# A two-direction selective scan on eight cores: SyncE's order of loads, a third count buffer, later products on ScalarE

### Which function is being tuned?

```python
x1 = einsum('ij,bcj->bci', spiral_eye, x).transpose(0, 2, 1)      # 2 x 4096 x 256
m1 = mamba(layernorm(x1), m1_...)
m2 = mamba(layernorm(flip(x1, axis=1)), m2_...)
out1 = einsum('ij,bcj->bci', despiral_eye, m1.transpose(0, 2, 1))
out2 = einsum('ij,bcj->bci', despiral_r_eye, m2.transpose(0, 2, 1))
out = einsum('oc,bchw->bohw', conv_w, concatenate([out1, out2], axis=1)) + conv_b

def mamba(u, ...):                       # 512 channels, 16 states, dt rank 16
    x, z = split(u @ in_proj)
    x = silu(causal_conv_of_4_taps(x) + conv_b)
    dt, Bs, Cs = split(x @ x_proj)
    delta = softplus(dt @ dt_w + dt_b);  A = -exp(A_log)
    h[t] = h[t-1] * exp(delta[t] * A) + (delta[t] * x[t]) * Bs[t]
    y[t] = sum over states of h[t] * Cs[t]
    return ((y + x * D) * silu(z)) @ out_proj
```

### What does the change do?

Five things change together.

- SyncE's loop issues, in iteration g, the B rows of step g, then pieces of matrices, then the C rows of step g-1 (before: B rows and C rows of step g, then pieces).
- Counted pieces have three buffers and are requested three steps after the count that frees the buffer (before: two, four steps). The first load into each buffer waits for the find that last used it.
- The space comes from `delta`, the step sizes: the lower two channel blocks have one buffer for all units, the upper two keep two. ScalarE waits for the readers of the lower blocks before it overwrites them.
- ScalarE takes the products of a step at other places: after its third and fourth exponential (before: second and fourth). The products of steps 10 and 15 of a unit are taken in the following step, after its first two exponentials.
- Transposes of gathered tiles are all made in step 12 (before: half in 15); `normalise` comes after the fourth exponential (before: second), `count` after the second (before: third); the last `silu_z` one step later.

```diff
-FIND_RING, COUNT_RING = PIECES, 2
+FIND_RING, COUNT_RING = PIECES, 3
-EARLY_RING = 16
+EARLY_RING = FIND_RING + COUNT_RING + 10
...
-GRAB = (0, 1, 0, 9)
+LATE_STEPS = (10, 15)
+
+GRAB = (0, 0, 1, 9)
+GRAB_LATE = (1, 9, 0, 0)
...
-TURN_AT = {i: (i // TC - 2) * STEPS_PER_UNIT + (12, 12, 15, 15)[i % TC] for i in range(EARLY_TILES, NT)}
+TURN_AT = {i: (i // TC - 2) * STEPS_PER_UNIT + 12 for i in range(EARLY_TILES, NT)}
...
-FIND_RELOAD, COUNT_RELOAD = 3, 4
+FIND_RELOAD, COUNT_RELOAD = 3, 3
...
-        self.delta = [c.take(KI * T).rearrange("p (k n) -> p k n", k=KI) for _ in range(2)]
+        self.delta_low = c.take(KH * T).rearrange("p (k n) -> p k n", k=KH)
+        self.delta_high = [c.take(KH * T).rearrange("p (k n) -> p k n", k=KH) for _ in range(2)]
...
-            for o in range(EARLY_TILES):
-                if slot_of(PIECES * o) == FIND_RING:
-                    queue.wait_ge(made, index["f", o] + 1)
+            o = max(q for q in range(PIECES * EARLY_TILES) if slot_of(q) == FIND_RING + p)
+            queue.wait_ge(made, index["f", o // PIECES] + 1)
...
+        def load_c(g):
+            n, s = divmod(g, STEPS_PER_UNIT)
+            first = DS + 2 * (s % PAIRS)
             if g >= C_RING:
                 sp.wait_ge(hc_pool, g - C_RING + 1)
                 sp.wait_ge(hc_vector, vector_times_c(g - C_RING, BLOCKS))
...
+        for g in range(UNITS * STEPS_PER_UNIT):
+            load_b(g)
             if not again:
                 for i in range(EARLY_TILES, NEYE - 1):
                     if FIND_AT[i] + FIND_RELOAD == g:
...
                 p = COUNT_AT.get(g - COUNT_RELOAD)
                 if p is not None and p + COUNT_RING < NEYE * PIECES:
                     load_count(sp, p + COUNT_RING)
+            if g:
+                load_c(g - 1)
+        load_c(UNITS * STEPS_PER_UNIT - 1)
...
-                if n >= 2:
+                if n and j < KH:
+
+                    act.wait_ge(u_ready, HALVES * (n - 1) + 1)
+                    act.wait_ge(da_ready, BLOCKS * (STEPS_PER_UNIT * (n - 1) + PAIRS))
+                elif n >= 2:
                     act.wait_ge(u_ready, HALVES * (n - 1))
...
+        late = []
         for n in range(UNITS):
             front = n + 1 < UNITS
             for s in range(STEPS_PER_UNIT):
                 todo = plan.step(n, s)
+                if s in LATE_STEPS:
+                    late, todo = todo, late
...
+                    for _ in range(GRAB_LATE[b]):
+                        if not late or s in LATE_STEPS:
+                            break
+                        p = late.pop(0)
+                        take(*p)
+                        after(*p)
...
-                    if b == 1 and not again:
+                    if b == 3 and not again:
                         for i in range(EARLY_TILES, NT):
                             if FIND_AT[i] + NORM_LATER == g:
                                 normalise(i)
-                    if b == 2 and not again and g in COUNT_AT:
+                    if b == 1 and not again and g in COUNT_AT:
                         count(COUNT_AT[g])
...
-                if not front and s in (SILU_AFTER, SILU_AFTER + 5):
+                if not front and s in (SILU_AFTER, SILU_AFTER + 6):
```

More of the change, by code:

```diff
@@ L386, in scan_phase @@
     ident, hb, x_in, x_pre, xs, zs = lay.ident, lay.hb, lay.x_in, lay.x_pre, lay.xs, lay.zs
-    delta, u, y_tok, yg, res, proj, state = lay.delta, lay.u, lay.y_tok, lay.yg, lay.res, lay.proj, lay.state
+    u, y_tok, yg, res, proj, state = lay.u, lay.y_tok, lay.yg, lay.res, lay.proj, lay.state
     b_bc, c_bc, a_neg = lay.b_bc, lay.c_bc, lay.a_neg
@@ L428, in saves, with delta_half, delta @@
         return sum(2 if vector_blocks(o) == BLOCKS - 2 else 3 for o in range(g + 1))
+    def delta_half(n, half):
+        return lay.delta_high[n % 2] if half else lay.delta_low
+    def delta(n, j):
+        return delta_half(n, j // KH)[:, j % KH]
     def state_of(g, b):
@@ L492, in sync_program, with load_b @@
                 sp.dma_start(x_in[b], xt_scr[b].rearrange("p (k n) -> p k n", k=KD)).then_inc(x_ld[b], 16)
-        for g in range(UNITS * STEPS_PER_UNIT):
+        def load_b(g):
             n, s = divmod(g, STEPS_PER_UNIT)
@@ L504, in sync_program @@
                 sp.wait_ge(hc_vector, vector_times_c(g - C_RING, BLOCKS))
-            sp.dma_start(c_bc[g % C_RING], bc_scr[n, DS + first:DS + first + 2].rearrange("(o s) t -> o (s t)", o=1)
+            sp.dma_start(c_bc[g % C_RING], bc_scr[n, first:first + 2].rearrange("(o s) t -> o (s t)", o=1)
                          .to_broadcast([P, 2 * T])).then_inc(c_ld[g % C_RING], 16)
+        for g in range(UNITS * STEPS_PER_UNIT):
+            load_b(g)
             if not again:
@@ L642, in tensor_program @@
                 for b in range(BLOCKS):
-                    for _ in range((LATE_MAKE if s in (10, 15) else MAKE)[b]):
+                    for _ in range((LATE_MAKE if s in LATE_STEPS else MAKE)[b]):
                         if todo:
@@ L717, in take @@
                 j = int(kind[1])
-                if n >= 2:
+                if n and j < KH:
+                    act.wait_ge(u_ready, HALVES * (n - 1) + 1)
+                    act.wait_ge(da_ready, BLOCKS * (STEPS_PER_UNIT * (n - 1) + PAIRS))
+                elif n >= 2:
                     act.wait_ge(u_ready, HALVES * (n - 1))
-                a = nc.scalar.activation(delta[n % 2][:, j], bank, ACT.Relu, scale=-1.0,
+                a = nc.scalar.activation(delta(n, j), bank, ACT.Relu, scale=-1.0,
                                          bias=lay.clip_dt[n // NCH][:, j:j + 1])
@@ L814, in softplus @@
         def softplus(f, j, n):
-            block = delta[n % 2][:, j]
+            block = delta(n, j)
             if f == 1:
@@ L899, in scalar_program @@
                 todo = plan.step(n, s)
+                if s in LATE_STEPS:
+                    late, todo = todo, late
+                    assert not todo
                 g = n * STEPS_PER_UNIT + s
@@ L914, in scalar_program @@
                     _, st, k = state_of(g, b)
-                    nc.scalar.activation(da_ps[:, b], delta[n % 2][:, k], ACT.Exp,
+                    nc.scalar.activation(da_ps[:, b], delta(n, k), ACT.Exp,
                                          scale=a_neg[n // NCH][:, k, st:st + 1]).then_inc(da_ready, 1)
@@ L964, in scalar_program @@
                                              accum_out=lay.misses[:, 2 * d + 1:2 * d + 2]).then_inc(missed, 1)
+        for p in late:
+            take(*p)
+            after(*p)
         save_low(UNITS * STEPS_PER_UNIT - 1)
@@ L988, in times_step @@
                 pool.wait_ge(bu_ready, (n - 1) * STEPS_PER_UNIT + PAIRS * (half + 1))
-            nc.gpsimd.tensor_tensor(u[:, blocks], delta[n % 2][:, blocks], xs[n % 2][:, blocks], ALU.mult).then_inc(u_ready, 1)
+            nc.gpsimd.tensor_tensor(u[:, blocks], delta_half(n, half), xs[n % 2][:, blocks], ALU.mult).then_inc(u_ready, 1)
         def gate(n, k):
@@ L1065, in step_sizes @@
             dve.wait_ge(soft, 2 * (KI * n + j // 2 * 2) + 2 + j % 2 + 1)
-            nc.vector.scalar_tensor_tensor(delta[n % 2][:, j], bank, dt_b[n // NCH][:, j:j + 1], delta[n % 2][:, j],
+            nc.vector.scalar_tensor_tensor(delta(n, j), bank, dt_b[n // NCH][:, j:j + 1], delta(n, j),
                                            ALU.add, ALU.max).then_inc(delta_ready, 1)
```

### Where does the old version spend its time?

The page is one execution under the profiler, slowest core; times in us unless marked ns, Lnnn a source line. Parts: engine busy times, 40 slices in busy tenths (PEclk is TensorE's granted clock), DMA queues, the critical chain, the costliest instruction groups (busy, mean ns, idle before and its releaser), DMA issues. The chain is left out here.

```text
span 3178.4 us, 26752 instructions; the slowest of 8 cores (3137.0 to 3178.4 us)
## 1 busy us (share of the span) xinstructions
PE 1724.8 (54%) x8290; PEld 1151.3 (36%) x8290; DVE 1748.1 (55%) x1915; ACT 1514.4 (48%) x3302; POOL 1757.6 (55%) x706
## 2 busy tenths in 40 slices
PE   4567676767666444445445445435545544354564
PEld 2244444444544233233233323323332422332453
DVE  0478777777777354454454454444454444454594
ACT  3566666666565433433433434334444344344362
POOL 0467777777788454454444444444444444454494
PEclk9678787878787667667667657657667676676676
DMA  9567766677766344344334344443443443433442
GB/s 277 160 204 212 232 218 206 219 209 218 228 196 186 126 133 136 122 140 140 127 132 144 116 131 139 133 152 119 136 150 120 144 141 105 154 122 117 126 146 90
DMA packets 150543, 501.18 MB, mean 158 GB/s; under 512 B 20560, under 2 KB 30032, under 8 KB 150384
## 3 DMA queue, kind: packets, MB, share of 16 engines
q1 hardware_dynamic: 132240, 472.90, 46.7%
q10 hardware_dynamic: 14304, 20.06, 1.9%
q0 software_dynamic: 3840, 6.32, 0.7%
HBM read 484.53 MB, written 14.68 MB: 157 GB/s over the span
## 5 line engine op out<-in xcount | busy, mean ns | idle before, releaser
L1028 POOL TENSOR_TENSOR arena<-arena 128x2048 f32<-128x2048 f32 x256 | 1157.6, 4522 | 195.4 <-issue 193.4
L1087 DVE TENSOR_TENSOR_SCAN da_ps<-da_ps,arena 128x512 f32<-128x512 f32 x728 | 908.4, 1279 | 263.2 <-ACT da_ps L915 177.7
L980 POOL TENSOR_TENSOR arena<-arena 128x512 f32<-128x512 f32 (+1 forms) x256 | 369.7, 1444 | 1074.9 <-ACT arena L780 768.5
L1087 DVE TENSOR_TENSOR_SCAN arena<-da_ps,arena 128x512 f32<-128x512 f32 x296 | 377.5, 1276 | 1018.2 <-ACT da_ps L915 1017.7
L618 PE MATMUL y_ps<-arena 128*128 128x128 f32 x4096 | 664.9, 325 | 245.1 <-POOL arena L980 147.1
L757 ACT ACTIVATE arena<-arena 128x1024 f32<-128x1024 f32 x192 | 202.7, 1056 | 1157.8 <-DMA arena<-spiral_dram 697.4
L618 PEld LDWEIGHTS y_ps<-arena 128*128 128x128 f32 x4096 | 593.1, 171 | 387.3 <-POOL arena L980 167.3
L915 ACT ACTIVATE da_ps<-arena 128x512 f32<-128x512 f32 x1024 | 683.5, 682 | 17.4 <-ACT arena L695 0.5
L1093 DVE TENSOR_TENSOR arena<-da_ps,arena 128x512 f32<-128x512 f32 x728 | 468.8, 673 | 0.0
L567 PE MATMUL g_ps<-arena 128*128 128x512 f32 x512 | 307.6, 744 | 198.3 <-ACT arena L705 89.6
L577 PE MATMUL g_ps<-arena 128*128 128x512 f32 x512 | 264.8, 666 | 68.9 <-ACT arena L723 67.8
(11 more groups left out here) (81 smaller groups left out, 1294.5 us busy)
## 6 DMA issues: line engine op xcount, KB each, us to landing
arena<-bc_scr SPq DMA_DIRECT2D x512, 512.0 KB, 6.2
arena<-spiral_dram SPq DMA_DIRECT2D x256, 512.0 KB, 8.5
arena<-despiral_dram SPq DMA_DIRECT2D x128, 512.0 KB, 7.0
tok_scr<-arena ACTq DMA_DIRECT2D x16, 512.0 KB, 3.0
xt_scr<-arena ACTq DMA_DIRECT2D x8, 512.0 KB, 7.9
arena<-xt_scr ACTq DMA_DIRECT2D x8, 512.0 KB, 4.9
arena<-in_proj_dram SPq DMA_DIRECT2D x2, 512.0 KB, 12.3
arena<-out_proj_dram SPq DMA_DIRECT2D x2, 512.0 KB, 12.9
```

Source lines behind the costliest of these rows:

```text
L980: nc.gpsimd.tensor_tensor(h, h, c_bc[g % C_RING][:, T:].unsqueeze(1).to_broadcast([P, BLOCKS - first, T]), ALU.mult).then_inc(hc_pool, 1)
L1028: nc.gpsimd.tensor_tensor(hb[g % RING].rearrange("p (s k) t -> p s k t", s=2), both, rows_b, ALU.mult).then_inc(bu_ready, 1)
L1087: nc.vector.tensor_tensor_scan(h, da_ps[:, b], hb[g % RING][:, b], where[:, st, k:k + 1], ALU.mult, ALU.add).then_inc(scanned, 1)
```

### How long did it take before?

| what | value |
|---|---|
| time, median of 3 (lowest to highest) | 3167.69 us (3166.5 to 3174.44) |
| the profiled execution's own time, and its span | 3180.27 us, 3178.4 us |
| spans of the 8 cores | 3137.0 to 3178.4 us |
| busy: PE, PEld, DVE, ACT, POOL | 1724.8, 1151.3, 1748.1, 1514.4, 1757.6 us |
| mean granted TensorE clock, core 0 | 0.719 |
| HBM read, written | 484.53 MB, 14.68 MB |

### Did it help?

New time over old: 0.6614, so faster.

| | before | after |
|---|---|---|
| median of the runs | 3167.1 us (3162.06 to 3174.44) | 2096.01 us (2085.96 to 2102.31) |
| ratio after to before | | 0.6614, 95% interval 0.6584 to 0.6644 |
| span of the profiled execution | 3178.4 us | 2092.2 us |
| units 0 to 5, 96 steps | 861 us, 9.0 a step | 753 us, 7.8 a step |
| units 6 to 14, 144 steps | 2038 us, 14.2 a step | 1066 us, 7.4 a step |

The work is the same: as many bytes, and 26752 instructions in either profile. Units 6 to 14 gave 972 us and units 0 to 5 gave 108 us. Stretches run from the first scan of their first step to the first scan of the step behind them. Some executions of any of these kernels run slower, with a lower TensorE clock on one half of the chip's cores; every ratio here leaves them out.

A forecast was written before the change was run, and what follows sets the result against it. The prediction took ScalarE's wait for its counted pieces to bound units 6 to 14. It summed 3168 - 835 (units 6 to 14) - 50 (units 0 to 5) = 2283 us, and predicted 2290 us, range 2190 to 2480.

The forecast's parts named there:

- The waits before the counts go almost wholly: Units 6 to 14: of a 14.2 us step, ScalarE's 7.4 us wait for the piece's transfer should go almost wholly.
- A step of units 6 to 14 then takes 8.4 us, as units 0 to 5 ran at 8.7 us, of which I left half of the count waits: Units 6 to 14: each of 144 steps falls from 14.2 to 8.4 us, saving 835 us.
- Units 0 to 5 give half of their 108 us of count waits: Units 0 to 5: half of 108 us of count waits may go, entered as 50 us saved.
- Traffic at 225 GB/s is about what the queues have carried: Units 6 to 14: 1.89 MB per step would run at 225 GB/s, just over the 214 already seen.
- The later products on ScalarE and the single lower step-size buffer cost nothing: ScalarE's products and the step-size buffer: they wait on work done steps earlier, at no cost that could be priced.
- The way to the slower side: C rows behind pieces hold VectorE: C rows behind up to five pieces hold VectorE each step 0.6 us longer than pieces held ScalarE: 3254 us, chance 0.02.

### Why was the prediction right in its main mechanism and wrong in its size?

The forecast was 2290 us (2190 to 2480), and the kernel took 2096.01.

The main cause of the result: SyncE, which issues its loads one after another from one program, asked for each counted piece (512 KB of a one-hot matrix that ScalarE reads to count its zeros) only behind C rows, the rows that the products by C read. Those C rows waited for work of the very step that needed the piece, so ScalarE stood 7.3 us in each of the 144 steps of units 6 to 14. Changing one constant of the kernel before, so that the piece is requested two steps earlier, took the time from 3171.58 to 2344.34 us, and the waits before counts in units 6 to 14 from 1054.6 to 115.4 us. The second cause, worth 219 us more, is SyncE's order: with the whole change but C rows issued a step earlier and ahead of the pieces, as in the kernel before, it took 2314.87 us, against 2096.01. Of the new order the step's delay of the C rows carries most: with that alone, C rows still ahead of the pieces, the kernel took 2050.35 us; with the pieces moved ahead of the C rows alone, 2145.94.

- *The waits before the counts go almost wholly.* Right: 1054.6 us became 1.5.
- *A step of units 6 to 14 then takes 8.4 us, as units 0 to 5 ran at 8.7 us, of which I left half of the count waits.* This step failed. A step takes 1066/144 = 7.4 us, and units 0 to 5 themselves fell from 9.0 to 7.8. They were no measure of an unhindered step: GpSimd waited 192.6 us there for B rows, which SyncE issues behind C rows that wait for GpSimd's product by C. It looked like a GpSimd idle time without a name ("issue"), and I had not asked what SyncE was waiting for (651.4 us at C rows, of 861). The change moves C rows a step later, and this wait fell to 35.9 us. The size of the slip: units 6 to 14 gave 972 us and not 835, units 0 to 5 gave 108 and not 50; the two differences make 195 us, which is all of 2290 - 2096 = 194. The 8.4 us fits a kernel in which the pieces alone are mended: with the one constant changed a step took 8.4 us, and GpSimd still waited 226.6/144 = 1.6 us of it for B rows.
- *Units 0 to 5 give half of their 108 us of count waits.* The path was wrong here too. With the one constant changed these waits went from 103.2 us to none, and units 0 to 5 gained only 19 us (861 to 842), as GpSimd still waited 174.3 us for B rows.
- *Traffic at 225 GB/s is about what the queues have carried.* It did not bind: 251 GB/s were moved in units 6 to 14, and 258 with C rows a step later but ahead of the pieces, where the kernel was faster still (2050.35 us).
- *The later products on ScalarE and the single lower step-size buffer cost nothing.* No cost shows: the change without the later products took 2111.24 us, too close to 2096.01 to tell; the step-size buffer was not run by itself. On the kernel before, the later products would have brought 4.4% (3031.75 us with them alone), 92 us of it out of the waits before the counts in units 6 to 14, of which the whole change leaves 1.5.
- *The way to the slower side: C rows behind pieces hold VectorE.* It happened, at 0.5 us a step (68.5 us in 144 steps) where I had priced some 8 us a step. Issuing C rows ahead of the pieces, still a step later, brought them to 10.2 us.

A missing third buffer was not what made the counts wait. The Trainium skill, Perfetto Trace Analysis, section Optimization Strategy, says that the same gap coming back in every step can mean too few buffers. The traces here differ: the gap of 7.3 us a step fell to 0.8 with two buffers and an earlier request, and three buffers with the old order still left 2.2 (312.3/143). The section's other advice, to look for what would let the dependency start sooner, fits.

### What carries over to other kernels?

When an engine waits for a transfer in every step, look at where its request stands in the issuing queue's program, and at what the requests ahead of it wait for: here SyncE's wait at C rows held back the pieces and the B rows behind them (1054.6 us of ScalarE's time in units 6 to 14, 192.6 us of GpSimd's in units 0 to 5). Before taking a faster stretch as the pace to come, ask what its engines wait for, and read the issuing engine's own waits for that. Requests with the latest release can come a step late rather than hold up those that could already go: here that alone took the changed kernel from 2314.87 to 2050.35 us.

The Trainium skill, DMA: Bandwidth & Descriptors, section Rules for kernel authors, advises issuing a transfer early and waiting for it late. The traces agree: a spiral piece took longer to land after the change (median 10.4 us against 8.5), and counts waited for next to nothing (1.5 us in units 6 to 14).

### What did the runs show of the hardware?

- All 8 cores at once each moved 251 to 252 GB/s for a millisecond (units 6 to 14 of the changed kernel), and 258 to 261 GB/s with C rows a step later and ahead of the pieces, at a DMA share of 0.88 on the profiled core. There the B and C rows landed in a median of 6.0 us, as they did in the same units of the kernel before at 133 GB/s.
- TensorE's granted clock rose as the waits went, without a change to its work: in units 6 to 14 from a mean of 0.68 of full speed, between its levels of 1.2 and 2.4 GHz, to 0.85 (every core: 0.67 to 0.69, then 0.84 to 0.85), and its busy time from 990.45 to 813.96 us. Before, the engine was busy for 49% of that stretch, after for 76%.
